# Running maxima of the first feed-forward product: two sets of three PSUM banks for three sets of two

## The edit

The six banks are used as two sets of three, banks 2-4 and 5-7. A group is computed as three banks, three banks and two banks, with one maximum for each, so three maxima instead of four. The sets alternate, from group to group too, so a fill waits for the maximum before the last one. The transposes for the next group stand behind the first and the second fill.

```diff
-        PAIR_OF_BANKS = (2, 4, 6, 4)
+        FIRST_OF_SET, F_OF_SET = (2, 5), ((0, 3), (3, 6), (6, 8))
...
+            def set_product(g, slot, k):
+                if later(g, 1) or k == 2:
+                    pe.wait_ge(f1_max_s, g * 3 + (k - 1))
+                b0 = FIRST_OF_SET[(slot + k) % 2]
+                for f in range(*F_OF_SET[k]):
+                    for c in range(CH):
+                        last = pe.matmul(bank[b0 + f - F_OF_SET[k][0]], w1q[:, c, f * P:(f + 1) * P],
+                                         xqT[:, c, bass.ds(g * GROUP, GROUP)], start=(c == 0), stop=(c == CH - 1))
+                last.then_inc(f1_done_s, 1)
+
             def step_b(g, slot, turn):
                 pe.wait_ge(xqT_ready, g + 1)
-                for k in range(FC // 2):
-                    if k == 3 or later(g, 1):
-                        pe.wait_ge(f1_max_p, g * (FC // 2) + (k - 1 if k % 2 else k - 3))
-                    first_product(g, k, PAIR_OF_BANKS[k], f1_done_p)
-                    if k % 2 == 0 and ahead(g, 1):
-                        turn_tokens(g + 1, 1 - slot % 2, k // 2)
+                for k in range(3):
+                    set_product(g, slot, k)
+                    if k < 2 and ahead(g, 1):
+                        turn_tokens(g + 1, 1 - slot % 2, k)
...
             def step_b(g, slot, turn):
-                for k in range(FC // 2):
-                    dve.wait_ge(f1_done_p, g * (FC // 2) + (k + 1))
-                    b0 = PAIR_OF_BANKS[k]
-                    dve.tensor_reduce(acc_max[:, 2 * k:2 * k + 2, bass.ds(g, 1)], psum[:, b0:b0 + 2], AX.X, ALU.max).then_inc(f1_max_p, 1)
+                for k, (f0, f1) in enumerate(F_OF_SET):
+                    dve.wait_ge(f1_done_s, g * 3 + (k + 1))
+                    b0 = FIRST_OF_SET[(slot + k) % 2]
+                    dve.tensor_reduce(acc_max[:, f0:f1, bass.ds(g, 1)], psum[:, b0:b0 + f1 - f0], AX.X, ALU.max).then_inc(f1_max_s, 1)
```

More of the change, by code:

```diff
@@ L205, in build @@
         ms_ready, centred, lnv_ready, rounded, xq_ready, xqt_done, xqT_ready = (sem(n) for n in ("ms_ready", "centred", "lnv_ready", "rounded", "xq_ready", "xqt_done", "xqT_ready"))
-        f1_done_p, f1_max_p, run_max_s, top_hid = (sem(n) for n in ("f1_done_p", "f1_max_p", "run_max_s", "top_hid"))
+        f1_done_s, f1_max_s, run_max_s, top_hid = (sem(n) for n in ("f1_done_s", "f1_max_s", "run_max_s", "top_hid"))
         hid_ready, diag_ready, bc_done, out_ready = (sem(n) for n in ("hid_ready", "diag_ready", "bc_done", "out_ready"))
@@ L908, in step_c @@
                     second_product(g, slot % 2, t)
-            pe.wait_ge(f1_max_p, GROUPS * (FC // 2))
+            pe.wait_ge(f1_max_s, GROUPS * 3)
             for k in range(FC // 2 - 1):
@@ L1116, in step_b @@
             def step_b(g, slot, turn):
-                for k in range(FC // 2):
-                    dve.wait_ge(f1_done_p, g * (FC // 2) + (k + 1))
-                    b0 = PAIR_OF_BANKS[k]
-                    dve.tensor_reduce(acc_max[:, 2 * k:2 * k + 2, bass.ds(g, 1)], psum[:, b0:b0 + 2], AX.X, ALU.max).then_inc(f1_max_p, 1)
+                for k, (f0, f1) in enumerate(F_OF_SET):
+                    dve.wait_ge(f1_done_s, g * 3 + (k + 1))
+                    b0 = FIRST_OF_SET[(slot + k) % 2]
+                    dve.tensor_reduce(acc_max[:, f0:f1, bass.ds(g, 1)], psum[:, b0:b0 + f1 - f0], AX.X, ALU.max).then_inc(f1_max_s, 1)
             groups(dve, step_b)
-            dve.wait_ge(f1_max_p, GROUPS * (FC // 2))
+            dve.wait_ge(f1_max_s, GROUPS * 3)
             dve.tensor_reduce(run_max[:], acc_max[:], AX.X, ALU.max).then_inc(run_max_s, 1)
```

## The computation

```python
def quant_act_uint8(x):
    s = maximum(max(x), EPS) / 255.0
    q = clip(round(x / s), 0.0, 255.0) * s
    return q, s

def quant_linear(x, w, b):
    xq, s_in = quant_act_uint8(x)
    wq, s_w = quant_weight_int8_perchannel(w)
    bq = quant_bias_int32(b, s_in, s_w)
    return einsum('btd,fd->btf', xq, wq) + bq

x = x + tanh(g_xattn[0]) * attention(layernorm(x), ctx, ctx, ...)
h = relu(quant_linear(layernorm(x), w1, b1))      # (64, 256, 1024)
x = x + tanh(g_ffn[0]) * quant_linear(h, w2, b2)
```

## Baseline

| | |
|---|---|
| time, median of 3 runs | 1599.49 us (1599.26 to 1599.88) |
| time of the profiled execution | 1597.81 us |
| its span | 1596.1 us |
| busy over the span: PE, DVE, ACT, POOL | 90%, 86%, 72%, 64% |
| busy from 1240 to 1260 us: PE, DVE, ACT, POOL | 17.77, 19.13, 13.11, 16.27 of 20 us |
| granted TensorE clock from 1220 to 1360 us | 1.00 of full speed |

### Its profile

One profiled execution on the slowest core, in us unless ns is written; L12 is line 12 of the kernel. 1 busy time (PEld: TensorE's weight loads), 2 busy tenths in 40 slices (PEclk: granted clock), 3 DMA queues, 4 the chain that ended last, 5 costly groups with the idle time before them and its releaser, 6 DMA issues.

```text
span 1596.1 us, 37412 instructions
## 1 busy us (share of the span) xinstructions
PE 1430.6 (90%) x12154; PEld 1034.8 (65%) x12200; DVE 1367.2 (86%) x2651; ACT 1156.3 (72%) x2168; POOL 1025.9 (64%) x1210
## 2 busy tenths in 40 slices
PE   4899999999999999999999999999938888899998
PEld 3667776777677677767776777677623443566665
DVE  4888888888888888888888888888858999778887
ACT  5777777777777777777777777777637665677876
POOL 6677777777677767676767676767539884233332
PEclk8999999999999999999999999999979999999999
DMA  4011111111111100111111101110014331154444
GB/s 134 21 34 34 42 39 32 32 42 39 32 32 42 39 32 32 42 39 32 32 42 39 32 32 42 39 32 24 21 60 133 106 107 63 58 158 153 144 146 158
DMA packets 99014, 95.68 MB, mean 60 GB/s; under 512 B 6816, under 2 KB 98720, under 8 KB 98976
## 3 DMA queue, kind: packets, MB, share of 16 engines
q1 hardware_dynamic: 98976, 95.19, 18.8%
HBM read 61.61 MB, written 33.55 MB: 60 GB/s over the span
## 4 chain that ended last, share of the span: by engine, by line
PE 52%; ACT 17%; DVE 15%; issue 14%; POOL 1%; DMA 1%; ACTq 0%; SPq 0%; DVEq 0%; POOLq 0%
PE psum L869 9%; ACT kT_hi L530 9%; PE psum L792 8%; PE psum L750 8%; PE psum L898 6%; PE psum L778 6%; ACT q_ops L538 5%; PE psum L779 5%; DVE acc_max L1120 4%; DVE kT_lo L962 3%; DVE m_neg L989 3%; PE psum L668 3%; PE psum L670 3%; PE psum L669 3%; DVE v_pair L971 2%
## 5 line engine op out<-in xcount | busy, mean ns | idle before, releaser
L551 ACT ACTIVATE probs<-psum 120x512 f32<-120x512 f32 x512 | 297.4, 594 | 191.3 <-PE psum L779 169.0
L396 POOL TENSOR_TENSOR kh_hi<-kT_hi,half_mask 128x480 fp32r<-128x480 f32 x256 | 245.0, 988 | 188.2 <-ACT kT_hi L530 188.2
L989 DVE TENSOR_REDUCE m_neg<-psum 128x4 f32<-128x480 f32 x512 | 321.7, 649 | 13.7 <-PE psum L750 3.1
L750 PE MATMUL psum<-kh_hi,q_ops 128*128 128x480 f32 x512 | 223.0, 436 | 85.8 <-DVE v_pair L971 76.4
L869 PE MATMUL psum<-xqT,w1q 128*128 (+1 forms) x978 | 249.0, 383 | 26.7 <-DVE acc_max L1120 18.3
L778 PE MATMUL psum<-q_ops,kh_hi 128*120 128x256 f32 x1024 | 270.8, 290 | 1.6 <-DVE x_max L1018 1.4
L779 PE MATMUL psum<-q_ops,kh_lo 128*120 128x256 f32 x1024 | 261.8, 281 | 0.0
L404 POOL TENSOR_TENSOR kh_lo<-kT_lo,half_mask 64x480 fp32r<-64x480 f32 x256 | 246.3, 980 | 0.0
L1003 DVE RECIPROCAL r_den<-psum 128x256 f32<-128x256 f32 x128 | 224.1, 1751 | 1.0 <-PE psum L792 1.0
L750 PEld LDWEIGHTS psum<-kh_hi,q_ops 128*128 128x128 f32 x512 | 96.9, 189 | 189.4 <-POOL kh_hi L396 92.3
L656 ACT ACTIVATE h_i<-psum,hid_bias,hid_scale 128x512 int16<-128x512 f32 x256 | 178.2, 778 | 55.6 <-PE psum L869 45.8
(11 more groups left out here) (161 smaller groups left out, 3275.5 us busy)
## 6 DMA issues: line engine op xcount, KB each, us to landing
x_t<-x_dram SPq DMA_DIRECT2D x64, 512.0 KB, 4.2
x_t<-in_x SPq DMA_DIRECT2D x64, 256.0 KB, 2.7
x_dram<-xres SPq DMA_DIRECT2D x64, 256.0 KB, 2.1
out<-y_t SPq DMA_DIRECT2D x32, 512.0 KB, 3.2
ctx_t<-in_ctx SPq DMA_DIRECT2D x64, 120.0 KB, 2.5
w_raw<-in_L_ffn_w SPq DMA_DIRECT2D x2, 1024.0 KB, 10.4
w_raw<-in_L_xattn_Wk SPq DMA_DIRECT2D x1, 256.0 KB, 3.8
w_raw<-in_L_xattn_Wv SPq DMA_DIRECT2D x1, 256.0 KB, 4.2
```

What stands on the lines that cost most here:

```text
L396: last = pool.tensor_tensor(kh_hi[:, par, c, h], kT_hi[:, c, h].bitcast(F32).unsqueeze(1).to_broadcast([P, HH, KEYS]), half_mask[:].unsque ...
L551: act.activation(probs[0:KEYS, c, hl:hl + 2], bank[B_ST[p % 2]][0:KEYS].rearrange("k (e s) -> k e s", e=2), ACT.Exp, scale=SCALE).then_inc ...
L750: pe.matmul(bank[B_S[u % 2]][:, 0:HH * KEYS], q_ops[:, par, c, h, 0, t * P:(t + 1) * P], kh_hi[:, par, c, h].rearrange("p h k -> p (h k)") ...
L989: dve.tensor_reduce(m_neg[:, par, t, h:h + 4], bank[B_S[u % 2]][:, 0:HH * KEYS].rearrange("p (h k) -> p h k", h=HH), AX.X, ALU.max, negate ...
```

## Forecast, written ahead of the run

VectorE was taken to set the pace before; after, a fill exposed behind the short maximum makes a group 5.20 us, 0.28 more. Times 32 that is 9 us, plus 0.4 for the longer first fill: 1,609 us, range 1,603 to 1,614.

## Timing with the edit

Run time stayed within half a per cent, up by 0.5%.

The changed kernel took 1607.56 us (median of 7 runs, 1603.52 to 1609.66) against 1599.19 us for the kernel before (7 runs, 1597.75 to 1599.88). The ratio is 1.005, with a 95% interval of 1.0038 to 1.0062: slower by 8.4 us.

What follows compares the result with a forecast made beforehand.

Steps and rivals of the forecast that it cites:

- The sum: Whole kernel: 9 us more over 32 groups plus 0.4 us at the stage's start, giving 1,609 us; slower by over 0.2%: chance 0.87.
- the groups: In the changed stage's 32 groups: each takes 0.28 us more, 5.20 instead of 4.92 us, 9 us in all.
- the first fill: At the start of the changed stage: TensorE's longer opening fill of banks adds 0.4 us once.
- that loop: Once a group: a three-bank set returns after 1.66 us, behind a 1.225 us maximum; 0.44 us show, period 5.20 us.
- Long maxima: VectorE's maxima over 1,536 elements: about 1.77 us each, at 1.06 ns an element.
- The fill: TensorE's six matmuls into a set of three banks: 5 x 0.217 + 0.379 = 1.46 us.
- The signal from VectorE to TensorE: Between a maximum's end and the first matmul into the banks it frees: about 0.08 us.
- idle under 1%: VectorE before the change: maxima of 1.225 us start every 1.231 us, so VectorE sets the pace at 4.92 us a group.
- The saving: One instruction's fixed part a group: maxima fall from 4.90 to 4.76 us, 4.5 us over 32 groups if VectorE never waited.

## Afterwards

### Why the prediction was right, and where its account of the kernel before was not

**The sum held.** 1,609 us was forecast, 1607.56 measured. The main cause of the slowdown is the one forecast: with two sets of banks, TensorE may start the next group's first fill (six matmuls) only when the second maximum has ended, and the short maximum that VectorE has meanwhile does not cover it. VectorE waits 0.61 us once a group, and the group takes 5.17 us for 4.93. With that fill shortened by three matmuls the kernel took 1589.69 us, by one matmul 1598.68 us with a wait of 0.40 us; with the second fill shortened by three, the wait stayed at 0.61 us and the time at 1606.62 us. The changed stage is 8.3 us longer, the medians differ by 8.4. Forecast were 9 us from the groups and 0.4 from the first fill; the profiles show 7.5 (165.0 for 157.5 from the first maximum to the last reduction) and 0.86, so part of the nearness is two errors of opposite sign.

**The sizes of that loop.** Long maxima were forecast at 1.77 us and took 1.75; from the first one's start to the second's it is only 1.68, since the later starts before the record of the earlier one ends. The fill was forecast at 1.46 and took 1.47. The signal from VectorE to TensorE was forecast at 0.08, worked out as if the maxima before were evenly spaced (they are not, and it was 0.05 there); it took 0.14 at this fill (0.06 at the fill of two banks), back it was 0.12 for 0.13. A group at 5.20 for 5.17 us: the errors were small and partly cancelled.

**The step that failed: what set the pace before.** The prediction read "idle under 1%" as VectorE setting the pace. It did not: what set it was the chain through two PSUM banks. Banks 4 and 5 took every second pair, so a fill of them could start only when their maximum had ended, with one other maximum to hide behind: 1.23 + 0.05 + 1.04 + 0.14 = 2.46 us, twice a group. With one matmul less in just those fills the kernel took 1588.94 us; with one less in the other two it did not get faster (1601.74 us, beside 1598.27 for the kernel before on that chip). Little of it showed as idle time, because a maximum of 1.22 us that starts 1.32 us after the last one leaves only 0.11 us of visible gap, while unheld ones start 1.14 us apart. And "under 1%" was itself a misreading: it set the mean duration, 1.225 us, against the mean spacing, 1.231 us, though the records overlap by 0.08 us. The busy time from 1240 to 1260 us, 19.13 of 20 us, left 4% idle, which is those two gaps in each group.

**The saving was mis-sized.** It was put at 4.5 us if VectorE never waited, 0.14 us a group for one instruction fewer. In the groups written out behind the loop VectorE waits for nothing once the fill that held it is shortened: three maxima then take 4.46 us (changed kernel, first fill three matmuls shorter) and four 4.53 (kernel before, fills of banks 4 and 5 one matmul shorter), so the instruction is worth 0.07 us a group, some 2 us in all. The larger part to be had was the wait for a fill, which the same misreading hid. With the first fill of the changed kernel shortened by three matmuls a group in the loop took 4.56 us, 0.37 us less than before, and the stretch from the first maximum to the last reduction 147.9 us for 157.5: 9.6 us. Little of that is due to one instruction fewer: four maxima, with the fills of banks 4 and 5 shortened, took nearly the same, 4.53 to 4.62 us, and the stretch 147.0. What both cut kernels removed was the wait for a fill. The change took away a tight spot worth 0.37 us a group and made one in which VectorE waits 0.61.

The forecast came out near since both periods were taken from rows: the old one as measured, whatever set it, the new one as a closed loop of maximum, signal, fill and signal.

**The first fill.** The longer first fill of the stage was put at 0.4 us and cost 0.86. From the end of the first copy to `xqT` to the first maximum it was 1201.21 - 1199.13 = 2.08 us, and after the change 1203.88 - 1200.94 = 2.94. TensorE had idled 19.9 us up to the transposes just ahead of it, and its granted clock was 0.50 (1.2 GHz) until after that fill, where a matmul starts every 0.43 us, not every 0.217; two more matmuls are 0.86 us.

The Trainium skill, "Perfetto Trace Analysis", section "Optimizing Scalar/DVE Operations", advises larger operations where VectorE is saturated, and breaking instructions up where it isn't but causes bubbles elsewhere. This case's trace agrees that the gain of larger operations hangs on that condition: in the loop before VectorE was held by a fill twice a group, and the larger maxima brought more waiting, not less. Smaller ones were not tried. The Trainium skill says on the same page, in the section "Optimization Strategy", that the same gap repeating on an engine that should be saturated can mean too few buffers; the 0.61 us before every group's first maximum is such a gap.

### What to carry to other kernels

Do not judge a producer and a consumer with few buffers by the consumer's busy share alone; follow one buffer round its loop (consume, signal, fill, signal) and compare it with what the others give it to hide behind. With two sets of buffers and fills of unequal size (three, three and two banks here) a long fill has to hide behind the shortest consumer step, so fewer and larger instructions can lose more than they save. Equal instructions whose start times alternate (1.14 and 1.32 us here) can be the sign of such a loop, even where little idle time is shown.

### What the runs showed of the hardware that was not expected

- VectorE's maxima over PSUM that nothing holds start before the record of the one ahead ends: 1.22 us records start 1.14 or 1.13 us apart, 1.75 us records 1.67. From 1,216 ns at 1,024 elements and 1,749 at 1,536, both unheld, an element costs 1.04 ns; the record's fixed part is then 0.15 us, of which about 0.07 us remains from start to start (1.13 and 1.67 us). An instruction saved is worth that, not the 0.15: unheld and written out, four maxima took 4.53 us and three 4.46. The Trainium skill, "Perfetto Trace Analysis", section "Optimizing Scalar/DVE Operations", says that the write-acknowledgement half of a profiled instruction overlaps with the next; the trace agrees that part of the record overlaps. It puts the fixed part on PSUM at about 125 ns of engine time; the 0.07 us here is less, and the measurement decides.
- The same chain is dearer in the loop than in the groups written out ahead of and behind it: the kernel before takes 4.72 us a written-out group (starts 1.14 and 1.22 us apart) and 4.93 in the loop, the changed one 5.06 and 5.17. From narrow cuts of the timeline of the kernel before, behind the loop:

```profile
1344.47 1.22 DVE L1120 TENSOR_REDUCE acc_max<-psum 128x2 f32<-128x1024 f32 x1
...
1345.69 1.23 DVE L1120 TENSOR_REDUCE acc_max<-psum 128x2 f32<-128x1024 f32 x1
...
1346.83 1.22 DVE L1120 TENSOR_REDUCE acc_max<-psum 128x2 f32<-128x1024 f32 x1
```

  And from the timeline of the changed kernel, behind its loop:

```profile
1357.74 1.46 PE L879 MATMUL psum<-xqT,w1q 128*128 128x512 bf16 x6 [0.72 <-DVE acc_max L1128]
...
1359.24 1.76 DVE L1128 TENSOR_REDUCE acc_max<-psum 128x3 f32<-128x1536 f32 x1 [0.51 <-PE psum L879]
```

  Here the maximum starts 0.04 us after the fill's end, in the loop 0.13 us after it. In the loop VectorE's sequencer computes an address between the two (0.06 us at 1284.24 in the kernel before). That this is what the tight chain pays for in the loop is inferred from its place; no run left it out.
